# A transformer layer in three-term float32 matmuls: filler matmuls left out, and each feed weight turned once instead of twice

## The diff under test

All four filler counts become 0. A feed weight is cast to float32 whole, turned once (3 banks for each of the 3 weights where it was 6), and split into high and low behind the turn: ACT writes the rounded bank to its place and then copies the raw bank to a second buffer, and POOL subtracts.

```diff
-BORDER_FILL, END_FILL, FIRST_FILL, WARM_FILL = 8, 4, (5, 5), 6
+BORDER_FILL, END_FILL, FIRST_FILL, WARM_FILL = 0, 0, (0, 0), 0
 W_ROUND = (16, 32, 48)
-W_TURN = tuple(first + k for first in W_ROUND for k in (1, 2, 3, 6, 7, 8))
+W_TURN = tuple(first + k for first in W_ROUND for k in (1, 3, 6))
...
-        wf_hi = front.kept[:].rearrange("p i t d -> p (i t d)")[:, 0:WN]
+        wf_turn = front.kept[:].rearrange("p i t d -> p (i t d)")[:, 0:WN]
+        wf_raw = front.xr[:].rearrange("p t d -> p (t d)").rearrange("p (b n) -> p b n", b=2)
...
-                    sp.wait_ge(wf_turned, 2 * W_BANKS * i)
+                    sp.wait_ge(wf_cast, i)
...
-            def weight_rest(i):
-                pool.wait_ge(wf_cast, i + 1)
-                pool.tensor_tensor(wf, wf, wf_hi, ALU.subtract).then_inc(wf_rest, 1)
+            def weight_rest(q):
+
+                pool.wait_ge(wf_copied, q + 1)
+                pool.tensor_tensor(weight_room(q, 1), wf_raw[:, q % 2], weight_room(q, 0).bitcast(F32), ALU.subtract).then_inc(wf_rest, 1)
...
-            def weight_high(i):
+            def weight_cast(i):
                 act.wait_ge(wf_in[i], 16)
                 if i > 0:
-                    act.wait_ge(wf_turned, 2 * W_BANKS * i - W_BANKS)
-                act.activation(wf_hi.bitcast(F32R), wf_int, ACT.Copy).then_inc(wf_rounded, 1)
-                act.wait_ge(wf_rounded, i + 1)
-                act.activation(wf, wf_int, ACT.Copy).then_inc(wf_cast, 1)
+                    act.wait_ge(wf_turned, W_BANKS * i)
+                act.activation(wf_turn, wf_int, ACT.Copy).then_inc(wf_cast, 1)
...
                 act.wait_ge(wf_turned, q + 1)
-                act.activation(to[:, r * CH:(r + 1) * CH], w_ps[:], ACT.Copy).then_inc(wf_kept, 1)
+                act.activation(weight_room(q, 0), w_ps[:], ACT.Copy).then_inc(wf_kept, 1)
+                if q >= 2:
+                    act.wait_ge(wf_rest, q - 1)
+                act.wait_ge(wf_kept, q + 1)
+                act.activation(wf_raw[:, q % 2], w_ps[:], ACT.Copy).then_inc(wf_copied, 1)
...
-                    pe.wait_ge(wf_rest if part else wf_rounded, i + 1)
+                    pe.wait_ge(wf_cast, i + 1)
                 if q >= 1:
-                    pe.wait_ge(wf_kept, q)
+                    pe.wait_ge(wf_copied, q)
...
-                    mm = pe.transpose(w_ps[:, a * P:(a + 1) * P], (wf if part else wf_hi)[:, at:at + P], consts.ident[:])
+                    mm = pe.transpose(w_ps[:, a * P:(a + 1) * P], wf_turn[:, at:at + P], consts.ident[:])
```

More of the change, by code:

```diff
@@ L283, in project, with weight_room @@
         k_ones, v_zero, v_ones = sem("k_ones0"), sem("v_zero0"), sem("v_ones0")
-        wf_rounded, wf_cast, wf_rest, wf_turned, wf_kept = [sem(n) for n in ("wf_rounded", "wf_cast", "wf_rest", "wf_turned", "wf_kept")]
+        wf_cast, wf_turned, wf_kept, wf_copied, wf_rest = [sem(n) for n in ("wf_cast", "wf_turned", "wf_kept", "wf_copied", "wf_rest")]
+        def weight_room(q, part):
+            i, r = divmod(q, W_BANKS)
+            to = ((gu_hi, gu_lo), (gu_hi, gu_lo), (wd_hi, wd_lo))[i][part]
+            to = to[:, i].rearrange("p k f -> p (k f)") if i < 2 else to[:].rearrange("p m d -> p (m d)")
+            return to[:, r * CH:(r + 1) * CH]
         SLOTS_OF = [(n, kind, i) for n in range(NCH) for kind, i in (("qk", 0), ("qk", 1), ("v", 0), ("qk", 2),
@@ L345, in _ @@
             for n in range(NCH - 1):
-                if n in (3, 5):
-                    load_weight((n - 1) // 2)
                 store_qk(n, 0)
@@ L356, in _ @@
                     load_x(n + 4)
+                if n in (2, 4):
+                    load_weight(n // 2)
                 if n in (3, 5):
@@ L407, in _ @@
             for n in range(NCH):
+                v_out(n, 0)
                 if n in (2, 4, 6):
-                    weight_rest(n // 2 - 1)
-                v_out(n, 0)
+                    weight_rest((n - 2) // 2 * W_BANKS)
                 if n + 2 < NCH:
@@ L413, in _ @@
                     normalise(n + 2)
+                if n in (2, 4, 6):
+                    weight_rest((n - 2) // 2 * W_BANKS + 1)
                 if n + 1 < NCH:
                     v_out(n, 1)
+                if n in (2, 4, 6):
+                    weight_rest((n - 2) // 2 * W_BANKS + 2)
         @block.scalar
@@ L433, in v_copy @@
                 act.activation(v_raw[:, i].rearrange("p t d -> p (t d)"), v_ps[:], ACT.Copy).then_inc(v_copied, 1)
-            def weight_high(i):
+            def weight_cast(i):
                 act.wait_ge(wf_in[i], 16)
                 if i > 0:
-                    act.wait_ge(wf_turned, 2 * W_BANKS * i - W_BANKS)
-                act.activation(wf_hi.bitcast(F32R), wf_int, ACT.Copy).then_inc(wf_rounded, 1)
-                act.wait_ge(wf_rounded, i + 1)
-                act.activation(wf, wf_int, ACT.Copy).then_inc(wf_cast, 1)
+                    act.wait_ge(wf_turned, W_BANKS * i)
+                act.activation(wf_turn, wf_int, ACT.Copy).then_inc(wf_cast, 1)
             def weight_keep(q):
-                i, part, r = q // (2 * W_BANKS), q // W_BANKS % 2, q % W_BANKS
-                to = ((gu_hi, gu_lo), (gu_hi, gu_lo), (wd_hi, wd_lo))[i][part]
-                to = to[:, i].rearrange("p k f -> p (k f)") if i < 2 else to[:].rearrange("p m d -> p (m d)")
                 act.wait_ge(wf_turned, q + 1)
-                act.activation(to[:, r * CH:(r + 1) * CH], w_ps[:], ACT.Copy).then_inc(wf_kept, 1)
+                act.activation(weight_room(q, 0), w_ps[:], ACT.Copy).then_inc(wf_kept, 1)
[3 more added lines that the diff above has]
+                act.activation(wf_raw[:, q % 2], w_ps[:], ACT.Copy).then_inc(wf_copied, 1)
             act.wait_ge(ident_made, 1)
@@ L465, in _ @@
                 if s in W_ROUND:
-                    weight_high(W_ROUND.index(s))
+                    weight_cast(W_ROUND.index(s))
                 if s in W_TURN:
@@ L620, in _ @@
                     maxima.fill(pe, unit0, 0, event, k)
-            pe.wait_ge(wf_kept, 6 * W_BANKS)
+            pe.wait_ge(wf_copied, 3 * W_BANKS)
             for i in range(BORDER_FILL):
```

## The program it belongs to

```python
def _L0_attn_ref(x, W_exp, b_exp, W_comp, b_comp):
    ...
    qkv = jnp.einsum('bsd,de->bse', x, W_exp) + b_exp
    ...
    scores = scores * mask - 10000000000.0 * (1.0 - mask)
    attn = jax.nn.softmax(scores, axis=-1)
    ctx = jnp.einsum('bhqk,bhkd->bhqd', attn, v)
    ...
    out = jnp.einsum('bsd,de->bse', ctx, W_comp) + b_comp
def _L0_ffn_ref(x, w_gate, w_up, w_down):
    SCALE = 1.0 / 127.0
    ...
    gate = jnp.einsum('bsd,hd->bsh', x, wg)
    up = jnp.einsum('bsd,hd->bsh', x, wu)
    h = jax.nn.silu(gate) * up
    return jnp.einsum('bsh,dh->bsd', h, wd)
x = x + _L0_attn_ref(_layernorm(x, axis=-1), L0_attn_W_exp, L0_attn_b_exp, L0_attn_W_comp, L0_attn_b_comp)
x = x + _L0_ffn_ref(_layernorm(x, axis=-1), L0_ffn_w_gate, L0_ffn_w_up, L0_ffn_w_down)
```

## Where the time went without the edit

| | value |
|---|---|
| time, median of 3 runs | 1168.57 us (1168.44 to 1174.42) |
| the profiled execution's own time | 1173.86 us |
| its span in the profile | 1172.0 us |
| PE busy | 1127.7 us (96%) |
| DVE busy | 907.4 us (77%) |
| ACT busy | 715.1 us (61%) |
| GpSimd (POOL) busy | 335.9 us (29%) |

### Profiler output for the unedited kernel

One profiled execution on the slowest core, in us unless ns is written; L12 is line 12 of the kernel. 1 busy time (PEld: TensorE's weight loads), 2 busy tenths in 40 slices (PEclk: granted clock), 3 DMA queues, 4 the chain that ended last, 5 costly groups with the idle time before them and its releaser, 6 DMA issues. The chain is left out here.

```text
span 1172.0 us, 19821 instructions
## 1 busy us (share of the span) xinstructions
PE 1127.7 (96%) x7300; PEld 640.6 (55%) x7300; DVE 907.4 (77%) x2276; ACT 715.1 (61%) x949; POOL 335.9 (29%) x425
## 2 busy tenths in 40 slices
PE   7999999999999999999999999999999999999998
PEld 5766644344444444444444443444443488888887
DVE  5688898888999899899988989988993255555553
ACT  4544377767767776787776777677677723222332
POOL 4855241142233214214222321421342411111100
PEclk9999998999999999999999999999998999999999
DMA  5898333015005103401500520241001011111101
GB/s 198 242 284 251 126 69 69 6 38 104 7 1 109 38 2 66 76 6 33 109 7 2 100 43 6 54 88 34 28 11 37 15 60 47 52 55 45 46 19 36
DMA packets 135793, 76.80 MB, mean 66 GB/s; under 512 B 91153, under 2 KB 114705, under 8 KB 135697
## 3 DMA queue, kind: packets, MB, share of 16 engines
q1 hardware_dynamic: 135696, 75.53, 25.9%
HBM read 45.62 MB, written 29.36 MB: 64 GB/s over the span
## 5 line engine op out<-in xcount | busy, mean ns | idle before, releaser
L824 ACT ACTIVATE probs<-score_ps 128x1024 f32<-128x1024 f32 (+3 forms) x640 | 537.4, 894 | 178.5 <-PE score_ps L917 173.4
L209 DVE TENSOR_REDUCE part_max<-ring 128x1 f32<-128x512 f32 x768 | 484.8, 684 | 49.0 <-PE ring L188 44.4
L188 PE MATMUL ring<-qk_sb 48*128 48x512 f32 (+3 forms) x1280 | 402.2, 433 | 18.9 <-DVE part_max L209 6.4
L188 PEld LDWEIGHTS ring<-qk_sb 48*128 48x128 f32 x1280 | 194.3, 185 | 310.5 <-DVE part_max L209 152.2
L937 PE MATMUL out_ps<-probs,v_sb 128*32 128x512 f32 (+3 forms) x2560 | 305.6, 550 | 0.0
L917 PE MATMUL score_ps<-qk_sb 50*128 50x512 f32 (+3 forms) x1280 | 253.0, 394 | 3.9 <-ACT probs L824 3.6
L206 DVE CUSTOM_DVE_ANT_0 unread<-ring,mask 128x384 bf16<-128x384 f32 (+3 forms) x512 | 225.9, 486 | 38.9 <-PE ring L188 38.2
L763 POOL TENSOR_SCALAR_AFFINE_SELECT probs<-probs 128x256 f32<-128x256 f32 x256 | 103.4, 410 | 377.1 <-ACT probs L824 374.5
L917 PEld LDWEIGHTS score_ps<-qk_sb 50*128 50x128 f32 x1280 | 141.4, 188 | 49.7 <-ACT probs L824 41.8
L1011 POOL TENSOR_TENSOR inv_sum<-ctx_raw,minus_one 128x16 f32<-128x16 f32 x32 | 93.0, 2906 | 177.6 <-ACT ctx_raw L804 174.4
L1167 ACT ACTIVATE silu<-g_ps 128x512 f32<-128x512 f32 x48 | 28.7, 598 | 122.5 <-PE u_ps L1297 122.5
(11 more groups left out here) (136 smaller groups left out, 1122.0 us busy)
## 6 DMA issues: line engine op xcount, KB each, us to landing
qk_sb<-qk_scratch SPq DMA_DIRECT2D x384, 64.0 KB, 2.5
qk_scratch<-qk_sb SPq DMA_DIRECT2D x32, 512.0 KB, 4.9
xt<-in_L_attn_x SPq DMA_DIRECT2D x8, 512.0 KB, 6.2
v_scratch<-v_sb SPq DMA_DIRECT2D x8, 512.0 KB, 5.4
v_sb<-v_scratch SPq DMA_DIRECT2D x32, 128.0 KB, 3.6
ctx_scratch<-ctx_out SPq DMA_DIRECT2D x32, 128.0 KB, 2.0
xr<-in_L_attn_x SPq DMA_DIRECT2D x8, 512.0 KB, 5.1
ctx_now<-ctx_scratch SPq DMA_DIRECT2D x8, 512.0 KB, 4.1
```

The costliest lines, as they stand in the source:

```text
L188: mm = pe.matmul(bank[:, e * n:(e + 1) * n], ops.q(h, ROWS, slice(q_at, q_at + P)), ops.k(h, ROWS, slice(x * CH, x * CH + n)), start=(e == ...
L209: read = dve.tensor_reduce(to, bank[:, here], AX.X, ALU.max)
L824: act.activation(probs[:, n % PRING, :, lo:CH], score_ps[pair][:, :, lo:CH], ACT.Exp, scale=SCALE).then_inc(probs_done, 1)
```

## Expected

PE was taken to set the pace in projection and attention, with DVE and DMA close behind. Terms summed to 5.7 us off, less 2.5 us back for the clock: about 3 us off, 1165.5 us, range 1160 to 1173 us.

## Measured

Change in run time: +0.34%.

The changed kernel took 1173.72 us (median of 20 runs) against 1168.53 us for the kernel before (median of 20 runs). The ratio is 1.0034, 95% interval 1.0017 to 1.0050. It is slower by a third of a per cent, and the interval leaves out 1. One of the 20 runs, at 1184.4 us, had a lower mean clock than the others (0.965, against 0.972 to 0.985); such runs are counted in the medians and ranges but not in the ratios. The profiled execution took 1173.97 us with a span of 1172.2 us; that of before was itself among the slower ones of its kernel (1173.86 us, span 1172.0), as it has a fall of the clock of its own later in attention (0.80 from 190 to 200 us and 0.69 from 200 to 210).

What follows compares the result with a forecast made beforehand.

Steps and rivals of the forecast that it cites:

- The step that failed: Clock around idle stretches, at launch and border: slow matmuls cost 1 to 2 us a time; 2.5 us added back.
- The fillers' own time: Attention's first two steps: fillers took 1.4 us each, ACT then idle 1.05 us; 1.5 us off for both steps.
- The launch: Six fillers from 5.8 to 8.7 us lie off the path; without them the fast matmuls may start later.
- The border: Between projection and attention: 8 fillers took 2.01 us, but DVE works until 135.0 us; about 0.9 us off.
- The end of attention: Four fillers of about 0.25 us each mostly cover the copy of the last bank; 0.3 us off.
- The weights: 36 of 72 weight transposes leave PE, 5.4 us at most; part becomes waits, so 3 us off.
- The way to the slower side: Launch and attention's first steps each run some 8 us more at 0.63 us a matmul; about 1175 us; chance 0.13.

## Afterwards

### Why the prediction was wrong

**The main cause.** The changed kernel took 1173.72 us and not less than before because the change takes out ten matmuls, five in each of attention's first two steps, whose results nobody reads. Without them the granted clock of TensorE falls from 1.00 to 0.50 shortly behind the start of attention and stays there for 24 to 31 us. In the changed kernel that was from 134 to 164.4 us, and the stretch from attention's first matmul to POOL's second scaling of a context took 46.99 us in place of 38.02. Taking those ten matmuls alone out of the kernel before made it slower, at a ratio of 1.0055 (1.0032 to 1.0078), with 45.28 us for the stretch. Putting them alone back into the changed kernel gave the stretch 38.07 us in the one profile taken, and a ratio of 1.0008, whose interval (0.9974 to 1.0042) is too wide to carry the argument by itself. Over whole executions the mean time at the low clock was 28 to 38 us in the kernels with these ten and 48 to 52 us in those without; taking only the ten out of the kernel before added 21 us (14 to 28).

**The step that failed.** The prediction put the whole cost of the clock at 2.5 us, on the ground that falls in the projection lasted some microseconds and cost 1 to 2 us each. It looked for them at the launch and in the gap at the border, and in its central value gave the ten fillers of attention no part in them. The fall that came with their removal made the stretch 9.0 us longer. The clock was the right thing to fear, but its price was wrong by more than three times, and so was the place: with the border's fillers put back alone, PE's idle time there was 0.60 us as before, and the clock fell all the same (44.98 us for the stretch). Behind the projection's falls come long, full matmuls, and they are short (in the kernel before 3.6 us, by its clock of 0.94 from 60 to 90 us). What follows at the start of attention is thin: score matmuls of 50 rows that shrink from 512 to 128 columns, and products into 32 columns of the array, with waits for ACT between them. The fillers, of full width, stood among them. That the thin work is why the clock stays down so long is argued from this contrast; no run changed the work behind the fall other than by the fillers.

**The fillers' own time.** The prediction counted 1.5 us off for the same ten, since ACT sat idle for 1.05 us behind the first five. That step held until the clock fell: with only those ten taken out of the kernel before, the scores of the third step started 4.36 us after attention's first matmul in place of 6.09, which is 1.7 us earlier, at a clock still at 1.00. The fall behind it turned the lead into a stretch 7.3 us longer. The row showed a real wait, but it was the smaller side of what the fillers did.

**The launch.** The prediction called the six first fillers off the path, and feared that the fast matmuls might start later without them. The first half was right and the fear was empty: the transposes began at 9.61 us in place of 9.62, and the matmuls reached their fast length at about 18.1 us in place of 18.4.

**The border.** Counted 0.9 us off. The gap between the projection's last matmul and attention's first went from 2.45 us, with the fillers in it, to 1.60: 0.85 us off. Right in size. With the border's fillers back alone the ratio was 1.0045, so they do not stop the long fall. Of two kernels without them but with the ten of the first steps, one had a fall of about 7 us that cost 2.6 us, and the other none.

**The end of attention.** Counted 0.3 us off. The gap from the last product to the first matmul of the feed part went from 1.42 us (928.52 to 929.94) to 0.97 (930.12 to 931.09): 0.45 us off.

**The weights.** Counted 3 us off. In pairs of profiles that differ only in the weight path, attention began 1.3 us earlier (136.50 and 135.20, all fillers in), 2.9 (134.69 and 131.82, none in) and 3.2 (135.39 and 132.20, only the ten in); short falls of the clock in the projection come and go between executions and may account for some of that scatter. So 3 us was at the upper end at the border. With the new path and all fillers the ratio was 1.0009 (0.9971 to 1.0047), and no gain shows in it. But the executions of that kernel happened to spend more time at the low clock (34.5 us in the mean, 27.8 in before, with a wide scatter in both), and at equal low-clock time it is an estimated 1.8 us (0.9 to 2.6) faster. The term was of the right sign and somewhat too large.

**The way to the slower side.** The prediction named it: fillers that hold the clock up, about 1175 us. It priced it at 8 us of low clock each in the launch and in attention, with no gain from the weights. The time was near, the place only half right: nothing changed in the launch, and attention had 31 us. That the time was near is in part luck, as a fall of nearly twice the length met gains that it had left out. The range ended at 1173 us, 0.7 us below the measured 1173.72. The ratio of 1.0034 lies within the 0.5% to which the prediction gave 0.67, but on the slower side of it, by the mechanism that it had held for unlikely.

**The sum.** By the profiles, the weights' 1.3 to 3.2, the border's 0.85 and the end's 0.45 come off, and 9.0 comes on; that is 4.5 to 6.4 us, where the medians differ by 5.2 us and the ratio stands for 4.0 us (0.0034 of 1168.53). The estimate over whole executions comes out close as well: 24 us more at the low clock (51.9 against 27.8) at 0.31 us each is 7.5 us on, and the 3.3 us by which the changed kernel is faster at equal low-clock time come off, which leaves 4.2 us. (The 27.8 us are those of 35 executions of before on another occasion.)

The Trainium skill, "TensorE: Matmul & The Clock Gate", section "What's actually happening", says that throttled is the default state of the clock and that activity releases it. The trace agrees: 512-column matmuls take 0.63 us at the launch and 0.39 behind 18.4 us, and the ten fillers, whose results nobody reads, held the upper level. The section "HAM oscillation — how this bites in real kernels" of the same page of the Trainium skill tells of waits behind short bursts after which the next work starts slow. Here the wait at the border was 1.60 us, the first matmul behind it was still fast (0.47 us), and the clock fell some 2 us later. By the profile's count PE was then busy for 29.95 of 30.40 us while the clock stayed at 0.50; so a busy PE in the profile is no sign that the clock will come back.

### What to carry to other kernels

A matmul whose result nobody reads can be worth more than its slot: before taking one out, look at the granted clock behind it and at what kind of work follows, as a low clock ahead of thin matmuls can last several times as long as one ahead of full ones. Price the fall by its length times the loss per microsecond that a slow stretch shows (0.28 to 0.30 us here), and do not take its length from short falls elsewhere in the kernel. Judge fillers place by place: of four loops here, the one in attention's first two steps carried the time. With the other three left out together the ratio was 1.0010 (0.9991 to 1.0029), so they neither gained nor lost anything measurable. And where a kernel's executions scatter, compare their mean clocks first: here a gain of 1.8 us was hidden under falls that come and go.

### What the runs showed of the hardware

- The clock came back only after 24 to 31 us of nearly unbroken matmuls at 1.2 GHz in the four kernels without the first steps' fillers. In the four with them it came back within about 7 us there or did not fall; the kernel before had one fall of about 10 us elsewhere, from 190 to 210 us.
- The same kernel has different falls in different executions: the mean clock of 35 executions of the kernel before ran from 0.975 to 0.996, and their times from 1161.95 to 1178.68 us. Across executions a microsecond at the low clock went with 0.31 us of time.
- With the same instructions in attention and the same idle 1.6 us at the border, the clock fell in one kernel's profile (0.81 in the stretch of 134 to 140 us) and held in another's (1.00). The two kernels differ in the weight path of the projection; one profile of each is not enough to say that a fall will or won't come.
- In the launch the records show a granted clock of 1.00 in the stretch up to 18.4 us, while matmuls of 512 columns took 0.63 us there and 0.39 behind it. The durations are the better witness at the start of a profile.
